# The down product of a quantised feed-forward layer with the weight held and four batches' rows moving

**Trace summary.** The page is one execution under the profiler, slowest core; times in us unless marked ns, Lnnn a source line. Parts: engine busy times, 40 slices in busy tenths (PEclk is TensorE's granted clock), DMA queues, the critical chain, the costliest instruction groups (busy, mean ns, idle before and its releaser), DMA issues. The chain is left out here.

```text
span 2577.5 us, 51783 instructions
## 1 busy us (share of the span) xinstructions
PE 2302.2 (89%) x17888; PEld 1831.7 (71%) x17888; DVE 1477.9 (57%) x2791; ACT 1254.2 (49%) x2706; POOL 630.9 (24%) x690
## 2 busy tenths in 40 slices
PE   8989999958899999947996999999999999699157
PEld 5769999947899999946884677676776766454045
DVE  5866666648111112326985666666666666447865
ACT  2223333331334343316774666666666666439744
POOL 1101111128344444453553122121212211000000
PEclk9999999967899999978998999999999999799679
DMA  2132222146699999951003655555555554002201
GB/s 86 38 94 70 70 69 69 47 142 210 207 347 342 345 343 344 342 168 34 1 0 67 143 136 128 130 138 129 137 127 131 137 129 107 14 1 96 76 32 38
DMA packets 375995, 339.27 MB, mean 132 GB/s; under 512 B 70226, under 2 KB 351852, under 8 KB 374636
## 3 DMA queue, kind: packets, MB, share of 16 engines
q1 hardware_dynamic: 311148, 294.61, 38.7%
q10 hardware_dynamic: 52480, 26.83, 4.1%
q0 software_dynamic: 12288, 16.79, 3.0%
HBM read 254.83 MB, written 83.37 MB: 131 GB/s over the span
## 5 line engine op out<-in xcount | busy, mean ns | idle before, releaser
L2299 ACT COPY rel_probT<-rel_ps_t 121x400 f32<-121x400 f32 x384 | 193.6, 504 | 169.1 <-PE rel_ps_t L2514 169.1
L2311 ACT ACTIVATE rel_prob<-rel_ps_s,rel_nmx 100x361 f32<-100x361 f32 x512 | 263.7, 576 | 2.9 <-DVE rel_nmx L2387 2.8
L1393 PEld LDWEIGHTS moe_ps_h<-moe_xeT,moe_w 128*128 128x128 f32 x2048 | 241.5, 194 | 5.1 <-issue 1.9
L2514 PE MATMUL rel_ps_t<-rel_ident,rel_prob 100*121 100x100 f32 x1536 | 237.5, 277 | 6.7 <-ACT rel_probT L2299 6.7
L1393 PE MATMUL moe_ps_h<-moe_xeT,moe_w 128*128 128x128 f32 x2048 | 242.1, 277 | 1.3 <-DVE moe_xeT L1553 1.3
L2514 PEld LDWEIGHTS rel_ps_t<-rel_ident,rel_prob 100*121 100x121 f32 x1536 | 200.8, 184 | 57.9 <-ACT rel_probT L2299 20.7
L2387 DVE TENSOR_REDUCE rel_nmx<-rel_ps_s 100x2 f32<-100x722 f32 x256 | 232.8, 909 | 8.8
L1393 PE MATMUL moe_ps_y<-moe_w,moe_hT 128*128 128x256 f32 x1024 | 231.4, 379 | 0.0
L1384 ACT ACTIVATE moe_hT<-moe_ps_h,moe_b 128x128 f32<-128x128 f32 x512 | 143.0, 376 | 138.2 <-PE moe_ps_h L1393 137.8
L1393 PEld LDWEIGHTS moe_ps_y<-moe_w,moe_hT 128*128 128x128 f32 x1024 | 189.6, 190 | 23.2
L2384 DVE TENSOR_TENSOR rel_ps_s<-rel_ps_s,rel_r_key 100x262 f32<-100x262 f32 x256 | 111.0, 434 | 106.3 <-PE rel_ps_s L2424 102.9
(11 more groups left out here) (430 smaller groups left out, 4924.6 us busy)
## 6 DMA issues: line engine op xcount, KB each, us to landing
moe_w<-in_L_ffn_w SPq DMA_DIRECT2D x128, 1024.0 KB, 9.2
rel_scores<-rel_r_ext SPq DMA_DIRECT2D x32, 818.8 KB
rel_r_key<-rel_scores SPq DMA_DIRECT2D x32, 818.8 KB
rel_weights<-rel_prob ACTq DMA_DIRECT2D x128, 204.7 KB
rel_by_dist<-rel_weights SPq DMA_DIRECT2D x32, 393.8 KB
mut_ctx_nat<-in_ctx SPq DMA_DIRECT2D x32, 363.0 KB
mut_ctx_T<-in_ctxT SPq DMA_DIRECT2D x16, 722.0 KB
rel_ctx_T<-in_ctxT SPq DMA_DIRECT2D x32, 361.0 KB, 9.4
```

The source lines that it names most:

```text
L1393: return nc.tensor.matmul(out, lhsT, rhs, start=(k == 0), stop=(k == n - 1))
L2299: nc.scalar.copy(probT[:, pg % 2, c], ps_pT).then_inc(s_t_sb, 1)
L2311: last = nc.scalar.activation(prob[:, t.parity, slot, :], ps_s[0:S, j, 0:L], ACT.Exp, bias=nmx[:, slot:slot + 1])
L2514: last = nc.tensor.transpose(ps_pT[:, j, :], prob[:, pt.parity, QUAD * pg + j, c * STEP:c * STEP + R], ident[0:S, 0:S])
```

**Timings so far.**

- median of 3 runs: 2581.55 us (2578.36 to 2587.2)
- profiled execution, its span: 2579.23 us, 2577.5 us
- busy in the span: PE, DVE, ACT: 2302.2, 1477.9, 1254.2 us
- quantisations (L2984) of two successive groups start: 2505.35, 2517.47 us
- first and last down product (L3039) start: 2474.9, 2566.5 us
- L3039 busy, records, mean of one: 86.1 us, 384, 386 ns
- L3039 idle before: 84.8 us, of it 78.9 for `ffd_oq` (L2984)

**Computes.**

```python
def act_qdq(x):                       # 16 bits, one scale for the whole tensor
    scale = jnp.maximum(jnp.max(jnp.abs(x)) / qmax, 1e-12)
    return jnp.clip(jnp.round(x / scale), -qmax - 1.0, qmax) * scale
...
    gate = act_qdq(gate * sig)
    o = act_qdq(gate * up)
    return o @ lpbq_dequant(w_down).T
...
x = _layernorm(x + _L1_ffn_ref(x, L1_ffn_w_gate, L1_ffn_w_up, L1_ffn_w_down), axis=-1)
```

**Modification.** The down matrix becomes the weight, in 12 blocks of 128 x 128, and the quantised rows of all four batches move past it in 400 columns. The sums then have the model dimension on the partitions: ScalarE copies them to SBUF (`yT`), TensorE turns them back by eight transposes per group into `ps_n`, and VectorE adds two batches at a time. TensorE's order is first half of group t, transposes of group t - 1, second half of group t. ScalarE's order is rounding of group t + 1, its two copies, deviations of group t.

```diff
--- before.py
+++ after.py
@@ -2937,7 +2937,9 @@
             orr = m.sb("rounded", [P, 2, IC, N])
             oq = m.sb("oq", [P, 2, IC, N])
             round_c = m.sb("round_c", [P, 1])
+            yT = m.sb("yT", [P, 2, KC, N])
             ps_y = m.ps("ps_y", [P, 4, 512])
+            ps_n = m.ps("ps_n", [P, 4, 512])
             halves = m.sb("halves", [S, G])
             diff = m.sb("diff", [S, G])
             both = m.sb("both", [S, G])
@@ -2945,8 +2947,8 @@
             spread = m.sb("spread", [S, 2, G])
             inv = m.sb("inv", [S, 2, G])
             eps = m.sb("eps", [S, 1])
-            s_const, s_r, s_q, s_y, s_sum, s_stats = (m.sem(n) for n in (
-                "constants", "rounded", "quantised", "summed", "rows_added", "stats_ready"))
+            s_const, s_r, s_q, s_y, s_yT, s_nat, s_sum, s_stats = (m.sem(n) for n in (
+                "constants", "rounded", "quantised", "summed", "sums_stored", "sums_turned", "rows_added", "stats_ready"))
             s_eps, s_step, s_log, s_rstd = (m.sem(n) for n in ("eps_set", "moment_steps", "logs", "deviations_inverted"))
             s_norm, s_out = m.sem("rows_normalised"), m.sem("rows_stored")
             block = ctx.enter_context(nc.Block())
@@ -2962,6 +2964,12 @@
                             act.wait_ge(s_q, nxt.i - 1)
                         nc.scalar.activation(orr[:, nxt.parity], gate[:, bass.ds(nxt.i, 1)].rearrange("p a c n -> p (a c) n"),
                                              ACT.Identity, bias=round_c[:], scale=o_inv).then_inc(s_r, 1)
+                    if nxt.within(GROUPS):
+                        for c in range(KC):
+                            act.wait_ge(s_y, KC * nxt.i + (c + 1))
+                            if c == 0 and (not isinstance(nxt.i, int) or nxt.i > 1):
+                                act.wait_ge(s_nat, 2 * nxt.i - 2)
+                            nc.scalar.copy(yT[:, nxt.parity, c, :], ps_y[:, 2 * nxt.parity + c, 0:N]).then_inc(s_yT, 1)
                     if t.within(GROUPS):
                         v = t.parity
                         act.wait_ge(s_step, 4 * t.i + 4)
@@ -2980,7 +2988,7 @@
                 def quantise(t):
                     dve.wait_ge(s_r, t.i + 1)
                     if not isinstance(t.i, int) or t.i > 1:
-                        dve.wait_ge(s_y, G * (t.i - 1))
+                        dve.wait_ge(s_y, KC * (t.i - 1))
                     nc.vector.tensor_scalar(oq[:, t.parity], orr[:, t.parity], ROUND, o_scale,
                                             ALU.subtract, ALU.mult).then_inc(s_q, 1)
 
@@ -3011,11 +3019,14 @@
                                                     inv[:, prev.parity, q:q + 1],
                                                     ALU.subtract, ALU.mult).then_inc(s_norm, 1)
                     if t.within(GROUPS):
+                        for h in range(2):
+                            rows = y_nat[:, bass.ds(t.i * G + 2 * h, 2), :]
+                            dve.wait_ge(s_nat, 2 * t.i + (h + 1))
+                            nc.vector.tensor_tensor(rows, rows, ps_n[0:S, 2 * t.parity + h, :].rearrange(
+                                "p (q d) -> p q d", q=2), ALU.add).then_inc(s_sum, 1)
                         for q in range(G):
                             b = t.i * G + q
-                            dve.wait_ge(s_y, b + 1)
-                            nc.vector.tensor_tensor(at(y_nat, b), at(y_nat, b), ps_y[0:S, q, 0:D], ALU.add).then_inc(s_sum, 1)
-                            dve.wait_ge(s_sum, b + 1)
+                            dve.wait_ge(s_sum, 2 * t.i + (q // 2 + 1))
                             nc.vector.bn_stats(at(keep["stats"], b), at(y_nat, b)).then_inc(s_stats, 1)
                         moments(t)
 
@@ -3030,17 +3041,38 @@
 
             @block.tensor
             def _(pe):
+                def down(t, k):
+                    if k == 0:
+                        pe.wait_ge(s_q, t.i + 1)
+                    if not isinstance(t.i, int) or t.i > 1:
+                        pe.wait_ge(s_yT, KC * (t.i - 2) + (k + 1))
+                    for c in range(IC):
+                        last = nc.tensor.matmul(ps_y[:, 2 * t.parity + k, 0:N], w_dT[:, c, k * P:(k + 1) * P],
+                                                oq[:, t.parity, c, :], start=(c == 0), stop=(c == IC - 1))
+                    last.then_inc(s_y, 1)
+
+                def turned(t):
+                    pe.wait_ge(s_yT, KC * t.i + KC)
+                    if not isinstance(t.i, int) or t.i > 1:
+                        pe.wait_ge(s_sum, 2 * t.i - 2)
+                    for h in range(2):
+                        for q in range(2):
+                            for k in range(KC):
+                                last = nc.tensor.transpose(
+                                    ps_n[0:S, 2 * t.parity + h, q * D + k * P:q * D + (k + 1) * P],
+                                    yT[:, t.parity, k, (2 * h + q) * S:(2 * h + q + 1) * S], ident[:])
+                        last.then_inc(s_nat, 1)
+
                 def turn(t):
-                    pe.wait_ge(s_q, t.i + 1)
-                    for q in range(G):
-                        if not isinstance(t.i, int) or t.i > 0:
-                            pe.wait_ge(s_sum, (t.i - 1) * G + (q + 1))
-                        for c in range(IC):
-                            last = nc.tensor.matmul(ps_y[0:S, q, 0:D], oq[:, t.parity, c, q * S:(q + 1) * S], w_dT[:, c, :],
-                                                    start=(c == 0), stop=(c == IC - 1))
-                        last.then_inc(s_y, 1)
-
-                turns(pe, turn, 0, 2, GROUPS, GROUPS)
+                    prev = t + -1
+                    if t.within(GROUPS):
+                        down(t, 0)
+                    if prev.within(GROUPS):
+                        turned(prev)
+                    if t.within(GROUPS):
+                        down(t, 1)
+
+                turns(pe, turn, 0, 2, GROUPS, GROUPS + 1)
 
 
 def bass_decoder(nc, io, out):
```

**Forecast.** The prediction took ScalarE's in-order program to bound the last stage: first group 10.4, gap 5.0, six groups of 19.7 (118), last 11.8, end 19.6; together 165 us against 102.6, 62 more, so 2644 us, range 2618 to 2662.

**Effect.** Slower: a run takes 2.2% more time than it did.

The kernel took 2641.69 us (2634.7 to 2643.27, 4 runs) against 2583.16 us before (2578.36 to 2587.2, 4 runs): a ratio of 1.0223, interval 1.0201 to 1.0246, or 58.5 us more. The profiled run spans 2639.3 us. Its last stage, from the first down product at 2481.66 us to the end, is 2639.3 - 2481.66 = 157.6 us long; before it was 2577.5 - 2474.9 = 102.6 us. So 55.0 us of the difference lie in the stage that was changed.

A forecast was written before the change was run, and what follows sets the result against it.

The forecast's parts named there:

- ScalarE's program order: Last stage: two new copies stand ahead of the next rounding, so it cannot run under the products; slower, chance 0.95.
- The gap: Between a group's last product and the next group's first: copy, table loads, logarithm, exponential, rounding, quantisation, signals; about 7.9 us.
- Its one assumption: Between two groups' products: the table load for the logarithm, 1.28 us, was taken to be placed behind the copies.
- The clock's term: After each idle time TensorE restarts at granted clock 0.50 for 3.1 us and a little more, costing 1.65 us.
- The work of a group: TensorE per group: 24 products, 8.7 us, and 8 transposes, some 1.4 us, make 10.1 us instead of 10.6.
- The end: End of the last stage: copy, both deviations, two normalisations, transposes, sums and store; 19.6 us against 11.0 before.
- The gap behind the first group: Last stage, after the first group's products: a gap of 5.0 us, as there is no deviation yet.
- The other side: If copies did not hold up the rounding, TensorE would set 8 x 10.1 us; near 2572 us; chance of faster 0.03.

**Why the prediction was right.**

**The main cause, as forecast, is ScalarE's program order.** The change put two copies of a group's sums between the rounding of that group and the rounding of the next. The second copy waits for the group's last product, so the next rounding, which needs nothing from those products, starts only behind them. TensorE then waits 7.67 us per group for copy, two table loads, logarithm, exponential, rounding and quantisation, and its waits inside the last stage grew from 5.9 to 50.5 us. With the rounding moved one group further ahead, and nothing else changed, the kernel took 2581.97 us instead of 2641.69, the same as the kernel before within the interval (0.9985, 0.9965 to 1.0004). With one wait added to the kernel before, by which ScalarE stands after each rounding until that group's last product is done, it took 2652.55 us against 2585.65 without it. So the order is enough for the loss, and without it there is none. The profiles show how it costs. Against the kernel with the rounding further ahead, the change as made has 41.6 us more waiting inside the stage (50.5 against 8.9), and its products are busy 15.8 us longer (84.9 against 69.1), because TensorE's clock falls in each wait. Together that is the 57.4 us between the two stages (157.6 against 100.2).

The Trainium skill, page "TensorE: Matmul & The Clock Gate", section "Architectural detail: the array is 16× 32×32, not 1× 128×128", says that ScalarE and VectorE work through their queues strictly first in, first out. The trace agrees for ScalarE: the rounding, with its input there since the stage before, started only at 2530.03 us, behind a copy that had sat 4.34 us waiting for the products and behind the deviations that followed it.

**The gap was sized well.** Between a group's last product and the next group's first the forecast put 7.9 us; 7.67 was measured. Its one assumption, that the table load for the logarithm would move behind the copies, held: the load starts at 2527.02, 0.02 us after the second copy ends. For this load the Trainium skill, page "ScalarE: Activation LUTs", section "What ACT_TABLE_LOAD costs", states 1283 ns and a drain of 1380 ns on top. The traces agree with the first (1.28 us) and differ on the second, and the measurement decides: the logarithm starts 0.01 us after the load and the next load 0.01 us after the logarithm, so no such drain is in this gap.

**The clock's term was too small.** The forecast let TensorE restart at the granted clock 0.50 behind each gap, for a little over 3.1 us, and priced that at 1.65 us. The first half of a group's product (12 records) took 5.69 to 7.34 us behind the seven gaps, where 4.20 us is the price at 1.00: 45.7 - 7 x 4.20 = 16.3 us, or 2.3 us each. With products that nobody reads put into the gaps, so that TensorE stayed busy, the clock stayed at 1.00, the first halves took 4.29 to 4.30 us, the stage shrank by 15.5 us and the kernel took 2624.53 us; that confirms both the cause and the size.

**The work of a group was put too high.** 10.1 us of products and transposes were forecast; with the gaps filled, and so at 1.00 throughout, a group's two halves and its transposes took 2510.00 - 2500.79 = 9.2 us. The price of 0.36 us per record came from an earlier stage's mean; here 12 records take 4.20 us, 0.35 each. Eight transposes add 0.9 us between the halves, not 1.4.

**The end was put too long.** Behind the last product 19.6 us were forecast; 2639.3 - 2622.0 = 17.3 us were measured. The forecast does not split the 19.6, so which part was too long stays open; the trace shows that the last group's transposes (1.08 us from 2622.57) run beside ScalarE's deviation and add nothing. The gap behind the first group was 4.37 us, 5.0 forecast.

Together the stage was forecast at 165 us and took 157.6: the work, the end and the gaps were too high by more than the clock was too low. That the total missed by only 2.3 us, 2644 against 2641.69, is luck: the medians differ by 58.5 us where the profiled stages differ by 55.0, which made up 3.5 of the 7.4 us, and the median before that the forecast built on, 2581.55 us, became 2583.16 with one more run, which made up 1.6. Both lie within what the unchanged part ahead of the stage varies between profiles, some 13 us.

**The other side** held that, if the copies did not hold up the rounding, TensorE alone would set the pace, 8 x 10.1 = 80.8 us in place of 91.6, and the time would be near 2572 us. The kernel with the rounding one group further ahead is that case, and it took 2582 us. Its products came close: 82.9 us from the first to the end of the last, 91.9 in the kernel before, with 1.1 to 1.8 us of waiting per group, in which TensorE stands until VectorE has done adds, statistics, moments and quantisation one after another. But the end behind the last product took 17.3 us instead of 10.7, and the other side had put nothing for that: of the 9.0 us won, 6.6 went back.

**What to carry to other kernels.**

When a change adds an instruction to an engine that also feeds the engine it waits for, write down that engine's order and ask what stands behind the new wait. Here ScalarE was busy for only some 39 us of the old stage's 102.6, and two copies of 0.49 us each still cost 58 us, because a rounding that was independent of them stood behind them. Put the work that feeds the next round ahead of the wait for this one, and count such a gap twice on TensorE: once as idle time (here 7.67 us), once as the slower restart (here 2.3 us on average).

**What was not expected of the hardware.**

The restart costs different amounts for the same gap: behind 7.67 us of idleness, 12 records took from 5.69 to 7.34 us. They differ by how long the clock stayed at its lower level: behind the restart at 2515.70 us the granted clock was 0.52 up to 2519.0 and 1.00 from there, behind the one at 2534.14 it was 0.50 up to 2539.4. Even the 4.37 us gap behind the first group was followed by a first half of 7.23 us, while behind waits of 1.1 to 1.8 us, on an engine otherwise busy, it took 4.29 us at a granted clock of 1.00.

The last stage starts at 2473.0, 2474.9, 2481.7, 2483.5 and 2486.4 us in the five profiles, although all that lies ahead of it is the same code. Differences of some 13 us between single profiles of this kernel say nothing about a change in its last stage; the length of the stage does.
